# A hand-scheduled attention layer on one core: the loop over pairs of tiles written out, mask and counts read in place

## The chip, the cores and the metric

The kernel runs on one core of a Trainium2 chip. The metric is the device time of one launch in microseconds (us), the median of several runs. The core's engines are named as the profile names them: PE (TensorE matmuls, with PEld for its weight loads), DVE (VectorE), ACT (ScalarE), POOL (GpSimd) and SP (SyncE, which here issues most of the transfers). They run their own instruction streams and meet only at semaphores.

## The reference, cut to what matters

The input `x` holds 4 x 1024 ids from 0 to 167. Every token is a row of one small table, so keys and values exist once per id, and attention over 1024 positions becomes attention over 168 ids that are weighted by how often each id occurs up to the query's position.

```python
h = softmax(table, axis=1)[x]                     # 168 x 512 table, x: 4 x 1024
a = layernorm(h)
q, k, v = a @ Wq.T, a @ Wk.T, a @ Wv.T            # 16 heads of 32
scores = where(causal, -inf, q @ k.T / sqrt(32))
h = h + (softmax(scores) @ v) @ Wp.T
a = layernorm(h)
scale = mean(abs(weight)); w_t = clip(round(weight / scale), -1, 1)
out = h + a @ (w_t * scale).T + bias
```

## The kernel before, in words

The 4096 tokens are 32 tiles of 128 queries, and two tiles make a pair (16 pairs). A preparation builds the key and value tables by id, and for each tile two arrays of 128 x 168: `count` (f32), how often each id has occurred up to each query, and `mask` (bf16), which is -1e30 where that count is zero. All 32 tiles of both stay in SBUF: `count` is filled by ACT ahead of the loop, `mask` by DVE in four parts, the last of them in pair 2.

The loop over pairs follows. A pair has 12 slots, written j = 0 to 11. In each slot one group of three heads (every sixth group has one head) enters a software pipeline: PE makes the scores of the group (`sc`, line 926). DVE adds the mask and takes the maximum (line 738, one instruction for each head, with a small read of the result after it). ACT takes the exponential into `W` (537). POOL multiplies it by the counts into `WC` (417 and 419). Three slots after the scores PE transposes that product (941, 942), ACT copies it out of PSUM (520), and one slot later PE multiplies it with the values (960, 964).

Behind the attention a tile goes through a tail that runs beside the groups of later tiles, six slots apart for the two tiles of a pair. DVE divides by the sum (765, 768). PE turns the tile (969), ACT and DVE split the result into two f16 parts (545, 776), and PE projects it with `wp` (986). DVE adds the residual into `h2` (786), takes the statistics (792, 795, 798), POOL makes the reciprocal root (435), and DVE normalises into `xn` (805). PE turns it (969 again), it is split again (550, 812), and PE multiplies it with the ternary weight (986). DVE writes the result `y` (820), and SP stores it (330). The turn of one tile writes the same PSUM bank `tl` from which line 820 of the tile before reads, so PE's wait on `out_ready` stands in front of the turn:

```python
pe.wait_ge(s_o, nkey(q, s) * 2 + 2)
wait(pe, s_out, nkey(q, s, -1))
turn(o32, s).then_inc(s_ot, 1)
```

With slots counted from 0 for the first tile of a pair and from 6 for the second, DVE's order is: slot 4: maximum of the group, copy of the mask, 765, 768, 786. Slot 5: maximum of the group of one head, 792, 795, 798, 820. Slot 6: maximum, copy of the counts, 805. PE's turn of the attention's output stands at the end of slots 0 and 6, the turn of `xn` at the end of slots 1 and 7. POOL's order is: slot 3: counts into a group, bias into `tbl` (449), and the fetch of the next residual rows (377). Slots 4 and 5: counts into a group each, and then 435.

Each engine's stream is written as the function `body(p)`. Pairs 0 to 2 are written out (`PEELED = 3`, so p is a Python number), pairs 3 to 14 are an on-chip loop (`Fori`, where p is a register), and pair 15 and two more calls, which only drain the pipeline, are written out again. Since the loop's body is one piece of code for all pairs, line 738 and lines 417 and 419 read two small buffers at fixed addresses, `mask_now` and `count_now`. DVE fills the slot of the next tile from `mask` in slots 4 and 10 (line 712), and that of the counts in slots 0 and 6 (756).

Of the kernel before, what the change touches and what calls it, by code (L numbers as in the profile page):

```python
# [24 lines left out]
def lm_tower_kernel(nc, ids, table, wq_t, wk_t, wv_t, wp_t, wf_t, bias, out, probs_dram):  # L25
# [43 lines left out]
    PEELED = 3  # L69
# [3 lines left out]
    with ctx:  # L73
# [68 lines left out]
        mask_now = sb("mask_now", [P, 2, T], BF16)  # L142
# [5 lines left out]
        count_now = sb("count_now", [P, 2, T], F32)  # L148
# [43 lines left out]
        s_av, s_now, s_mnow = sem("attended"), sem("count_now_set"), sem("mask_now_set")  # L192
# [10 lines left out]
        def known(p):  # L203
            return p.__class__ is int

        def group_behind(p, j, lag):

            back = (j - lag) // SLOTS
            q, jj = p + back, (j - lag) % SLOTS
            if known(p) and not 0 <= q < PAIRS:  # L210
                return None
            return q, jj

        def tile_behind(p, j, at):

            if (j - at) % NG:
                return None
            d = (j - at) // NG
            q, s = p + d // 2, d % 2
            if known(p) and not 0 <= q < PAIRS:  # L220
                return None
            return q, s
# [7 lines left out]
        def wait(eng, s, value):  # L230

            if not known(value) or value > 0:
                eng.wait_ge(s, value)
# [15 lines left out]
        def ring_index(p, kind, i):  # L249

            if known(p) and p < 0:
                return i
            at = uses.index((kind, i))
            if known(p) and p >= PAIRS - 1:
# [4 lines left out]
        def ring_bank(kind, i):  # L259
            return (GU - LT + uses.index((kind, i))) % 2  # L260
# [6 lines left out]
        def bank_at(p, kind, i):  # L267

            if known(p):
                return ring[ring_index(p, kind, i) % 2]  # L270
            return ring[ring_bank(kind, i)]
# [4 lines left out]
        def _(sp):  # L276
# [43 lines left out]
            def body(p):  # L320
                for j in range(SLOTS):
                    if not known(p) or p < PAIRS - 1:
                        for u in units_after(j):

                            sp.wait_ge(s_ring_out, ring_index(p, "g", u) + 1)
                            spread(p, u)
                    if (t := tile_behind(p, j, OUT_AT)) is not None:
                        q, s = t
                        sp.wait_ge(s_out, nkey(q, s, 1))
                        sp.dma_start(out_rows[bass.ds(q * (2 * P) + s * P, P), :], y[:, s, :]).then_inc(s_store[s], 16)  # L330

            for p in range(PEELED):
                body(p)
            with sp.Fori(PEELED, PAIRS - 1) as p:
                body(p)
            body(PAIRS - 1)
            body(PAIRS)
            body(PAIRS + 1)
# [4 lines left out]
        def _(pool):  # L343
# [27 lines left out]
            def fetch_ids(q, s):  # L371

                nc.gpsimd.tensor_copy(prow_id[:, s:s + 1], ids_col[:, bass.ds(q * 2 + s, 1)]).then_inc(s_pid, 1)
# [33 lines left out]
            def weight(q, jj):  # L407
# [4 lines left out]
                if not known(q) or gkey(q, jj) >= NW:  # L412
                    pool.wait_ge(s_ring_in, ring_of_group(q + (jj - NW) // SLOTS, (jj - NW) % SLOTS) + 1)
                w, c = W[:, jj % NW, 0:n, :], count_now[:, jj // NG:jj // NG + 1, :]
# [7 lines left out]
            def body(p):  # L422
                for j in range(SLOTS):

                    if (t := group_behind(p, j, LW)) is not None:
                        q, jj = t
                        if jj % NG == 0:
                            pool.wait_ge(s_now, nkey(q, jj // NG, 1))
# [9 lines left out]
                    if (t := tile_behind(p, j, B_AT)) is not None:  # L438
                        q, s = t
                        more = not known(q) or q < PAIRS - 1  # L440
# [12 lines left out]
            for p in range(PEELED):  # L453
                body(p)
            with pool.Fori(PEELED, PAIRS - 1) as p:
                body(p)
            body(PAIRS - 1)
            body(PAIRS)
            body(PAIRS + 1)

        @block.scalar
        def _(act):
# [48 lines left out]
            def body(p):  # L511
                for j in range(SLOTS):
# [10 lines left out]
                    if not known(p) or p < PAIRS - 1:  # L523
# [6 lines left out]
                    if group_behind(p, j, 0) is not None:  # L530
# [3 lines left out]
                        if not known(p) or gkey(p, j) >= NW:  # L534
# [17 lines left out]
            for p in range(PEELED):  # L552
                body(p)
            with act.Fori(PEELED, PAIRS - 1) as p:
                body(p)
            body(PAIRS - 1)
            body(PAIRS)
            body(PAIRS + 1)

        @block.vector  # L560
        def _(dve):
# [146 lines left out]
            scores_out = dve.alloc_register("scores_out")  # L708
# [6 lines left out]
            dve.wait_ge(s_mask, 1)  # L715
            copy_mask(0, 0)
            dve.wait_ge(s_mnow, 1)

            def body(p):
                for j in range(SLOTS):  # L720

                    if group_behind(p, j, 0) is not None:
                        n = len(heads[j % NG])


                        if j % NG == 0:
                            wait(dve, s_mnow, nkey(p, j // NG, 1))
                        if known(p):
# [13 lines left out]
                    if known(p) and (p, j) == WP_AT:  # L742
                        prepare_wp()
                    if known(p) and (p, j) in MASK_AT:
# [34 lines left out]
                    if (t := tile_behind(p, j, N_AT)) is not None:  # L779
# [3 lines left out]
                        if known(q) and q == 0:  # L783
# [39 lines left out]
            for p in range(PEELED):  # L823
                body(p)
            dve.reg_mov(scores_out, PEELED * SLOTS)
            with dve.Fori(PEELED, PAIRS - 1) as p:
                body(p)
            body(PAIRS - 1)
            body(PAIRS)
            body(PAIRS + 1)  # L830

        @block.tensor
        def _(pe):
# [59 lines left out]
            def gather(pair, u, bank, step):  # L893
# [4 lines left out]
                                      oh_row[:, kc, bass.ds(pair * (2 * P), 2 * P)], start=(kc == 0), stop=(kc == 1))  # L898
# [31 lines left out]
            def transposes(p, j):  # L930
# [4 lines left out]
                if known(p) and gkey(q, jj) == 0:  # L935
# [8 lines left out]
            def attend(q, jj, step):  # L944
# [4 lines left out]
                if step == 0:  # L949
                    pe.wait_ge(s_ring_out, ring_of_group(q, jj) + 1)  # L950
                    if known(q) and gkey(q, jj) == 0:
# [24 lines left out]
            def project(q, s, passes, which, step, ready, done, made_once):  # L976


                for k, i in enumerate(which):
                    if i is not None and k * STEPS // len(which) == step:  # L980
                        if i == 0:
                            pe.wait_ge(ready, nkey(q, s, 1))
                            if known(q) and q == 0:
# [8 lines left out]
            def body(p):  # L992
                for j in range(SLOTS):
# [6 lines left out]
                    for step in range(STEPS):  # L1000
                        if (t := group_behind(p, j, LA)) is not None:
                            attend(*t, step)
                        if not known(p) or p < PAIRS - 1:
# [20 lines left out]
            for p in range(PEELED):  # L1024
                body(p)
            with pe.Fori(PEELED, PAIRS - 1) as p:
                body(p)
            body(PAIRS - 1)
            body(PAIRS)
            body(PAIRS + 1)  # L1030
# [27 lines left out]
```

## Time and profile before

| what | before |
|---|---|
| median of 3 runs | 580.48 us (579.32 to 581.62) |
| profiled execution: span from first to last instruction | 575.1 us |
| what lies around the span, against the median | 5.4 us (4.2 to 6.5) |
| mean granted clock of TensorE | 0.934 of full |
| PE busy | 514.5 us (89%) |
| DVE busy | 451.3 us (78%) |
| POOL busy | 353.7 us (62%) |
| ACT busy | 337.7 us (59%) |

The profile describes one execution, and it gives that execution's span alone, without what lies around it. The last row of times is therefore the difference to the median of the other runs. Busy time of PE depends on the granted clock: at half clock (1.2 GHz instead of 2.4) the same matmul counts up to twice as long.

### The profile page before, as it was taken

The numbers are of one execution on the slowest core, as the hardware profiler recorded it, in microseconds if no ns is written. First come the engines' busy times: TensorE is split into PE (matmuls) and PEld (weight loads), VectorE is DVE, ScalarE is ACT, GpSimd is POOL, SyncE is SP. The second block draws the span as 40 slices with busy tenths as digits, with TensorE's granted clock in tenths as the row PEclk, the third lists the DMA queues.
The fourth block names the chain that finished last, engine by engine and source line by source line (L and its number), as shares of the span: only waits on it lengthen the run. The fifth ranks groups of instructions, "written<-read, shape, count | busy, mean of one in ns | idle before, by whom it ended". The sixth has DMA issues, their size and how long they took to land.

```text
span 575.1 us, 14307 instructions
## 1 busy us (share of the span) xinstructions
PE 514.5 (89%) x3878; PEld 417.5 (73%) x3878; DVE 451.3 (78%) x1543; ACT 337.7 (59%) x877; POOL 353.7 (62%) x540
## 2 busy tenths in 40 slices
PE   1984899989898989989898989899998989898985
PEld 0621888878787878878787878788787888786851
DVE  6965587898888886878789877878788878788653
ACT  2164487757575756657575746566576757475620
POOL 4232477767676766767576756667676747676731
PEclk9998599999999988989899979999899979899887
DMA  8914030313131312213131313122231313131010
GB/s 242 368 24 103 9 74 19 95 55 92 48 101 36 94 52 62 66 49 91 42 91 55 91 36 82 60 67 64 59 86 41 87 54 92 36 86 62 20 56 36
DMA packets 53785, 42.93 MB, mean 75 GB/s; under 512 B 11602, under 2 KB 44370, under 8 KB 53634
## 3 DMA queue, kind: packets, MB, share of 16 engines
q1 hardware_dynamic: 51010, 34.01, 21.1%
q0 software_dynamic: 2752, 8.65, 5.5%
q8 instruction: 11, 0.18, 0.1%
q14 instruction: 12, 0.10, 0.1%
HBM read 16.35 MB, written 8.73 MB: 44 GB/s over the span
## 4 chain that ended last, share of the span: by engine, by line
PE 66%; DVE 19%; issue 6%; SPq 3%; POOL 2%; DMA 1%; ACT 1%; DVEq 0%; POOLq 0%; ACTq 0%
PE tl L986 18%; PE av L960 11%; PE ring L941 8%; DVE mask_now L712 7%; PE av L964 6%; PE sc L926 6%; PE tl L969 6%; PE ring L896 5%; PE ring L942 3%; DVE sc L738 2%; DVE wv L820 2%; DVE wv L786 2%; SPq L307 2%; DVE st L792 1%; PE av L872 1%
## 5 line engine op out<-in xcount | busy, mean ns | idle before, releaser
L417 POOL TENSOR_TENSOR WC<-W,count_now 128x384 f32<-128x384 f32 x192 | 174.2, 907 | 125.0 <-ACT W L537 101.8
L738 DVE CUSTOM_DVE_ANT_0 sc<-sc,mask_now,down 128x168 f32<-128x168 f32 x512 | 176.3, 396 | 82.1 <-PE sc L926 81.5
L537 ACT ACTIVATE W<-sc,nb 128x168 f32<-128x168 f32 x512 | 172.9, 416 | 79.2 <-DVE nb L738 75.7
L986 PE MATMUL tl<-ids_row,oh_sum 128*128 128x512 f16 x640 | 192.7, 386 | 1.7 <-DVE oh_sum L812 1.4
L960 PEld LDWEIGHTS av<-v_a,WT 128*128 128x128 f32 x1024 | 157.4, 203 | 12.7 <-ACT WT L520 1.3
L960 PE MATMUL av<-v_a,WT 128*128 128x33 f32 x1024 | 150.8, 255 | 0.9 <-DMA v_rest<-v_b 0.9
L520 ACT COPY WT<-ring 128x512 f32<-128x512 f32 x192 | 109.4, 570 | 44.4 <-PE ring L942 43.3
L941 PE MATMUL ring<-ident,WC 128*128 128x128 f32 x512 | 94.1, 288 | 0.3 <-ACT WT L520 0.2
L986 PEld LDWEIGHTS tl<-ids_row,oh_sum 128*128 128x128 f16 x640 | 70.7, 120 | 21.5 <-issue 3.5
L926 PE MATMUL sc<-kstack,q 128*128 128x168 f16 x512 | 73.0, 248 | 7.9 <-DMA q<-qx 6.9
L419 POOL TENSOR_TENSOR WC<-W,count_now 128x120 f32<-128x120 f32 x192 | 80.0, 417 | 0.0
L964 PE MATMUL av<-v_rest,WT 120*128 120x99 f32 (+1 forms) x384 | 79.2, 289 | 0.0
L964 PEld LDWEIGHTS av<-v_rest,WT 120*128 120x128 f32 (+1 forms) x384 | 65.5, 198 | 18.3 <-issue 13.3
L969 PE MATMUL tl<-ident,wk 128*128 128x128 f32 x256 | 44.4, 301 | 31.3 <-DVE wv L820 28.0
L738 DVE DVE_READ_ACCUMULATOR2_ANT nb<- 128x1 f32 x512 | 72.2, 141 | 0.0
L896 PE MATMUL ring<-oh_row,qstack 128*128 (+1 forms) x240 | 68.9, 292 | 0.0
L499 ACT CAST qx<-ring 128x512 f16<-128x512 f32 x60 | 35.4, 590 | 56.9 <-PE ring L896 56.0
L926 PEld LDWEIGHTS sc<-kstack,q 128*128 128x128 f16 x512 | 48.8, 104 | 25.0 <-issue 7.7
L941 PEld LDWEIGHTS ring<-ident,WC 128*128 128x128 f32 x512 | 60.0, 149 | 6.2 <-issue 0.9
L712 DVE COPY mask_now<-mask 128x168 bf16 (+1 forms) x32 | 64.1, 2002 | 0.0
L969 PEld LDWEIGHTS tl<-ident,wk 128*128 128x128 f32 x256 | 33.4, 160 | 34.7 <-issue 30.4
L942 PE MATMUL ring<-ident,WC 128*120 128x128 f32 x192 | 55.2, 287 | 0.0
(109 smaller groups left out, 531.0 us busy)
## 6 DMA issues: line engine op xcount, KB each, us to landing
q<-qx SPq DMA_DIRECT2D x256, 64.0 KB, 2.1
out<-wv SPq DMA_DIRECT2D x32, 256.0 KB, 2.0
ids_row<-ids SPq DMA_DIRECT2D x1, 2048.0 KB, 9.9
wk<-wk_t SPq DMA_DIRECT2D x1, 1024.0 KB, 8.5
wq<-wq_t SPq DMA_DIRECT2D x1, 1024.0 KB, 12.4
wv<-wv_t SPq DMA_DIRECT2D x1, 1024.0 KB, 15.3
wp<-wp_t SPq DMA_DIRECT2D x1, 1024.0 KB, 12.5
wf<-wf_t SPq DMA_DIRECT2D x1, 1024.0 KB, 14.6
```

What stands on the lines that cost most here:

```text
L417: nc.gpsimd.tensor_tensor(wide, w[:, :, 0:P], c[:, :, 0:P].to_broadcast([P, n, P]), ALU.mult).then_inc(s_weighted, 1)
L520: nc.scalar.copy(WT[:, jj % NWT, 0:used // P, :], bank_at(p, "t", j)[:, 0:used].rearrange("p (a i) -> p a i", i=P)).then_inc(s_ring_out, 1)
L537: ex = nc.scalar.activation(W[:, j % NW, a, :], sc[j % 2][:, a * T:a * T + T], ACT.Exp, bias=nb[:, j % 4, a:a + 1], scale=-1.0)
L712: nc.vector.tensor_copy(mask_now[:, s % 2:s % 2 + 1, :], mask[:, bass.ds(q * 2 + s, 1), :]).then_inc(s_mnow, 1)
L738: mx = nc.vector.tensor_tensor_reduce(scored, scored, m, down[:, 0:1], -NEG, ALU.add, ALU.min, nb[:, j % 4, a:a + 1])
L896: mm = nc.tensor.matmul(bank[:, v * 2 * P:(v + 1) * 2 * P], qstack[:, kc, UH * u + 2 * v:UH * u + 2 * v + 2, :, :].rearrange("p h r d -> p ...
L926: mm = nc.tensor.matmul(sc[j % 2][:, a * T:a * T + T], q4[:, h, s * P:s * P + P], kstack[:, h, :], start=True, stop=True, skip_group_check ...
L941: nc.tensor.transpose(bank[:, a * P:a * P + P], w[:, a * P:a * P + P], ident[:])
L960: nc.tensor.matmul(av[b][:, at:at + V1], WT[:, jj % NWT, step, :], v_a[:, h, :], start=(h in (0, HB0)), stop=False, skip_group_check=True)
L964: nc.tensor.matmul(av[b][:, at:at + n * V1], WT[0:n * TB, jj % NWT, n, :], v_rest[0:n * TB, g, 0:n * V1], start=False, stop=(g in (NG // 2 ...
L969: mm = nc.tensor.transpose(tl[s][:, c * P:c * P + P], src[:, s, c * P:c * P + P], ident[:])
L986: mm = nc.tensor.matmul(tl[s][:], a[:, s, c, :], b[:, c, :], start=(i == 0), stop=(i == len(passes) - 1))
```

## The change

All pairs are written out on every engine: the `Fori` loops go, and with them the register arithmetic for addresses and for the values that the waits compare with. The two buffers `mask_now` and `count_now` go, and with them the 32 copies of line 712 and the 32 copies of line 756, and the semaphores between these copies and their readers. Line 738 reads `mask[:, tile, :]`, and lines 417 and 419 read `count[:, tile, :]`. In place of the removed waits DVE waits for the part of `mask` that its tile lies in, and POOL for the half of `count`, both filled in the preparation or in the first three pairs.

```diff
-        mask_now = sb("mask_now", [P, 2, T], BF16)
-        count_now = sb("count_now", [P, 2, T], F32)
...
-                w, c = W[:, jj % NW, 0:n, :], count_now[:, jj // NG:jj // NG + 1, :]
+                w, c = W[:, jj % NW, 0:n, :], count[:, nkey(q, jj // NG):nkey(q, jj // NG, 1), :]
...
-                            pool.wait_ge(s_now, nkey(q, jj // NG, 1))
+                            pool.wait_ge(s_cnt, 2 * TPB * (q // TPB + 1))
...
-            def copy_mask(q, s):
-
-                nc.vector.tensor_copy(mask_now[:, s % 2:s % 2 + 1, :],
-                                      mask[:, bass.ds(q * 2 + s, 1), :]).then_inc(s_mnow, 1)
...
+                        tile = nkey(p, j // NG)
                         if j % NG == 0:
-                            wait(dve, s_mnow, nkey(p, j // NG, 1))
-                        if known(p):
-                            dve.wait_ge(s_score, gkey(p, j, 1))
-                        else:
-
-                            dve.reg_add(scores_out, scores_out, 1)
-                            dve.wait_ge(s_down, 1)
-                            dve.wait_ge(s_score, scores_out)
-                        m = mask_now[:, j // NG, :]
+                            dve.wait_ge(s_mask, tile // TPB + 1)
+                        dve.wait_ge(s_score, gkey(p, j, 1))
+                        m = mask[:, tile, :]
...
-                    if j % NG == NG - 2 and group_behind(p, j, -2) is not None:
-                        copy_mask(p, j // NG + 1)
-
-                    if j % NG == 0 and group_behind(p, j, 0) is not None:
-                        if not known(p) or p > 0:
-                            q, jj = p - 1, j + NG - 1
-                            dve.wait_ge(s_weighted, gkey(q, jj, 1) * 2)
-                        nc.vector.tensor_copy(count_now[:, j // NG:j // NG + 1, :],
-                                              count[:, bass.ds(p * 2 + j // NG, 1), :]).then_inc(s_now, 1)
...
-            for p in range(PEELED):
+            for p in range(PAIRS + 2):
                 body(p)
-            dve.reg_mov(scores_out, PEELED * SLOTS)
-            with dve.Fori(PEELED, PAIRS - 1) as p:
-                body(p)
-            body(PAIRS - 1)
-            body(PAIRS)
-            body(PAIRS + 1)
```

The last piece stands on each of the five engines in the same form (the lines with `scores_out` on DVE alone).

The first place is DVE's stream in slots 4 and 5 of a pair inside the loop, from the last maximum of slot 4 to line 820, on which PE's turn waits. `ISA` and `REGISTER_ALU` rows work on registers, except those with names of tiles, which are the maxima. Before:

```order
L738 ISA sc,nb<-sc,mask_now,down 128x168
L738 ISA nb 128x1
L712 ISA
L712 COPY mask_now<-mask 128x168
L763 REGISTER_ALU
L765 RECIPROCAL rden<-av 128x7 [waits attended]
L766 REGISTER_ALU
L768 TENSOR_TENSOR wk<-av,rden 128x224 [waits oT_psum,rden_set]
L782 ISA [waits h_psum]
L786 SCALAR_TENSOR_TENSOR wv<-tl,down,lnt 128x512 [waits h2b_ready,prow_in0]
...
L233 REGISTER_ALU [waits h2b_ready,y_psum]
L820 SCALAR_TENSOR_TENSOR wv<-tl,thr,tbl 128x512 [waits stored1]
```

The same stretch of the changed kernel, whose line numbers are lower (697 is the maximum, 714 to 735 are the former 765 to 786, and 769 is the former 820):

```order
L697 ISA sc,nb<-sc,mask,down 128x168
L697 ISA nb 128x1
L714 RECIPROCAL rden<-av 128x7 [waits attended]
L717 TENSOR_TENSOR wk<-av,rden 128x224 [waits oT_psum,rden_set]
L735 SCALAR_TENSOR_TENSOR wv<-tl,down,lnt 128x512 [waits h2b_ready,prow_in0,h_psum]
...
L769 SCALAR_TENSOR_TENSOR wv<-tl,thr,tbl 128x512 [waits stored1,h2b_ready,y_psum]
```

The copy and the register rows are gone, everything else keeps its order, and the maximum names `mask` as its input.

The second place is POOL's stream at the change from one tile to the next (slots 5 and 6), from the reciprocal root to the first group of the new tile. Before:

```order
L435 TENSOR_TENSOR rstd<-vs,neg_half 128x1 [waits xn_ready]
L410 REGISTER_ALU
L413 REGISTER_ALU [waits exp_ready]
L417 TENSOR_TENSOR WC<-W,count_now 128x128 [waits ring_filled]
L419 TENSOR_TENSOR WC<-W,count_now 128x40
L428 REGISTER_ALU
L410 REGISTER_ALU [waits count_now_set]
L413 REGISTER_ALU [waits exp_ready]
L417 TENSOR_TENSOR WC<-W,count_now 128x384 [waits ring_filled]
```

The same stretch of the changed kernel (its 419 is the former 435, its 401 and 403 the former 417 and 419):

```order
L419 TENSOR_TENSOR rstd<-vs,neg_half 128x1 [waits xn_ready,varscaled]
L401 TENSOR_TENSOR WC<-W,count 128x128 [waits ring_filled,exp_ready]
L403 TENSOR_TENSOR WC<-W,count 128x40
L401 TENSOR_TENSOR WC<-W,count 128x384 [waits ring_filled,exp_ready,count_set]
```

POOL's work keeps its order. The wait for DVE's copy became a wait for ACT's early filling of `count`.

## Rows read from the trace of the kernel before

**Rows 1.** The page, parts 1 and 2: busy time, and granted clock in 40 slices.
```profile
PE 514.5 (89%) x3878; PEld 417.5 (73%) x3878; DVE 451.3 (78%) x1543; ACT 337.7 (59%) x877; POOL 353.7 (62%) x540
...
PEclk9998599999999988989899979999899979899887
```

**Rows 2.** Waits of the span: engine, line, released by: us, times, longest.
```profile
PE tl L969 <- DVE wv L820: 28.0, 15, 2.2
```

**Rows 3.** Windows: length, busy us of PE, PEld, DVE, ACT, POOL, then PE's clock.
```profile
112.40:520.20 407.80, 382.92 (x3071) 321.88 (x3069) 335.51 (x1199) 259.83 (x677) 275.92 (x417) 0.95 0.25 67
...
172.80:203.20 30.40, 28.45 (x237) 23.56 (x236) 25.97 (x94) 19.84 (x53) 21.23 (x33) 1.00 0.26 69
203.20:236.00 32.80, 30.88 (x237) 26.23 (x236) 25.32 (x93) 20.23 (x53) 21.13 (x33) 0.90 0.24 64
213.20:220.00 6.80, 6.80 (x40) 6.54 (x41) 4.02 (x22) 4.24 (x11) 2.53 (x5) 0.55 0.14 48
...
530.30:537.20 6.90, 6.86 (x37) 6.58 (x38) 4.60 (x22) 4.29 (x12) 2.96 (x5) 0.54 0.10 39
```

**Rows 4.** The chain that ended last, in one pair: start, length, what.
```profile
206.78 2.89 DVE mask_now L712
...
212.27 0.76 DVE wv L820
...
213.17 1.08 PE tl L969 x4
```

**Rows 5.** Timeline of that pair, POOL and DVE around the copy of the mask.
```profile
206.16 1.05 POOL L377 DMA_INDIRECT lnt<-probs_by_id,prow_id  x1 [0.16 <-issue]
...
206.64 3.03 DVE L712 COPY mask_now<-mask 128x168 bf16 x1
...
208.60 0.99 POOL L417 TENSOR_TENSOR WC<-W,count_now 128x384 f32<-128x384 f32 x1
```

**Rows 6.** Timeline: slots 5 to 6, then 11 to 0, of that pair.
```profile
208.18 0.23 PE L926 MATMUL sc<-kstack,q 128*128 128x168 f16 x1
...
210.80 0.44 PE L964 MATMUL av<-v_rest,WT 120*128 120x99 f32 x2
...
227.50 0.24 PE L926 MATMUL sc<-kstack,q 128*128 128x168 f16 x1
...
229.32 0.75 DVE L820 SCALAR_TENSOR_TENSOR wv<-tl,thr,tbl 128x512 f32<-128x512 f32 x1
...
230.73 0.60 PE L969 MATMUL tl<-ident,wk 128*128 128x128 f32 x4
```

**Rows 7.** By line: L712, L805 (ns: minimum, median, longest), L756 (busy us, mean).
```profile
L712 DVE COPY mask_now<-mask x32: 200/1670/3120, 50.4 to 523.5; 128x168 bf16 x24, 128x168 bf16<-128x168 bf16 x8
...
L805 DVE TENSOR_SCALAR wk<-wv,mv,rstd x32: 533/540/1487, 92.6 to 564.6; 128x512 f32<-128x512 f32 x32
...
L756 DVE COPY count_now<-count 128x168 f32 (+1 forms) x32 | 8.8, 274 | 0.0
```

**Rows 8.** Timeline: the last waits of PE's turn, and L805 in the drain.
```profile
530.34 1.09 PE L969 MATMUL tl<-ident,wk 128*128 128x128 f32 x4 [2.15 <-DVE wv L820]
...
555.64 0.63 PE L969 MATMUL tl<-ident,wk 128*128 128x128 f32 x4 [1.12 <-DVE wv L820]
...
555.43 1.25 POOL L449 TENSOR_TENSOR tbl<-wv,bias_b 128x512 f32<-128x512 f32 x1
...
555.49 1.49 DVE L805 TENSOR_SCALAR wk<-wv,mv,rstd 128x512 f32<-128x512 f32 x1
```

**Rows 9.** L805 and PE's turn of its result, in a pair inside the loop.
```profile
183.65 0.54 DVE L805 TENSOR_SCALAR wk<-wv,mv,rstd 128x512 f32<-128x512 f32 x1
...
184.98 0.60 PE L969 MATMUL tl<-ident,wk 128*128 128x128 f32 x4
```

**Rows 10.** Transfers, 112 to 172 us: packets, MB, share; KB each, us to landing.
```profile
q8 instruction: 4, 0.07, 0.5%
...
q<-qx SPq DMA_DIRECT2D x32, 64.0 KB, 2.1
```

More of the change, by code:

```diff
@@ L68, in lm_tower_kernel @@
     G_AT = (7, 9, 10, 11)
-    PEELED = 3
     INV_SQRT = float(HD) ** -0.5
@@ L209, in group_behind @@
             q, jj = p + back, (j - lag) % SLOTS
-            if known(p) and not 0 <= q < PAIRS:
+            if not 0 <= q < PAIRS:
                 return None
@@ L219, in tile_behind @@
             q, s = p + d // 2, d % 2
-            if known(p) and not 0 <= q < PAIRS:
+            if not 0 <= q < PAIRS:
                 return None
@@ L230, in wait @@
         def wait(eng, s, value):
-            if not known(value) or value > 0:
+            if value > 0:
                 eng.wait_ge(s, value)
@@ L321, in body @@
                 for j in range(SLOTS):
-                    if not known(p) or p < PAIRS - 1:
+                    if p < PAIRS - 1:
                         for u in units_after(j):
@@ L439, in body @@
                         q, s = t
-                        more = not known(q) or q < PAIRS - 1
+                        more = q < PAIRS - 1
                         pool.wait_ge(s_h2, nkey(q, s, 1))
@@ L451, in body @@
                             fetch(s)
-            for p in range(PEELED):
+            for p in range(PAIRS + 2):
                 body(p)
[L455 to L459, printed above, removed]
         @block.scalar
@@ L521, in body @@
                             "p (a i) -> p a i", i=P)).then_inc(s_ring_out, 1)
-                    if not known(p) or p < PAIRS - 1:
+                    if p < PAIRS - 1:
                         for u in units_after(j):
@@ L550, in body @@
                         nc.scalar.copy(x_hi[:, s], tl[s][:].rearrange("p (c i) -> p c i", c=KC)).then_inc(s_xhi, 1)
-            for p in range(PEELED):
+            for p in range(PAIRS + 2):
                 body(p)
[L554 to L558, printed above, removed]
         @block.vector
@@ L782, in body @@
                         dve.wait_ge(s_prow[s], q * 16 + 16)
-                        if known(q) and q == 0:
+                        if q == 0:
                             dve.wait_ge(s_down, 2)
@@ L897, in gather @@
                                       qstack[:, kc, UH * u + 2 * v:UH * u + 2 * v + 2, :, :].rearrange("p h r d -> p (h r d)"),
-                                      oh_row[:, kc, bass.ds(pair * (2 * P), 2 * P)], start=(kc == 0), stop=(kc == 1))
+                                      oh_row[:, kc, pair * (2 * P):(pair + 1) * (2 * P)], start=(kc == 0), stop=(kc == 1))
                 if step == 3:
@@ L934, in transposes @@
                 pe.wait_ge(s_ring_out, e - 1)
-                if known(p) and gkey(q, jj) == 0:
+                if gkey(q, jj) == 0:
                     pe.wait_ge(s_va, 2)
@@ L950, in attend @@
                     pe.wait_ge(s_ring_out, ring_of_group(q, jj) + 1)
-                    if known(q) and gkey(q, jj) == 0:
+                    if gkey(q, jj) == 0:
                         pe.wait_ge(s_va, 2)
@@ L982, in project @@
                             pe.wait_ge(ready, nkey(q, s, 1))
-                            if known(q) and q == 0:
+                            if q == 0:
                                 pe.wait_ge(made_once, 1)
@@ L1002, in body @@
                             attend(*t, step)
-                        if not known(p) or p < PAIRS - 1:
+                        if p < PAIRS - 1:
                             for u in units_after(j):
@@ L1022, in body @@
                         turn(xn, s).then_inc(s_xt, 1)
-            for p in range(PEELED):
+            for p in range(PAIRS + 2):
                 body(p)
[L1026 to L1030, printed above, removed]
 def kernel(x, L0_tok_catid_time_matrix, L0_attn_Wq, L0_attn_Wk, L0_attn_Wv, L0_attn_Wp, L0_ffn_weight, L0_ffn_bias):
```

37 lines of the change are left out of this document (11 added, 26 removed).

## Prediction

> **What bounds the kernel now.** I read the page first. PE is busy for 89% of the span, DVE for 78%, POOL and ACT for around 60%, and the granted clock of PE stands at full in the middle of the run only for part of the time: its row falls to 8 or 7 again and again [rows 1]. So there are two questions: what keeps a busy PE from being busy all the time, and what lets its clock fall.
>
> The waits answer the first. Between the start and the drain PE waits for one thing only, line 820 on DVE, 28.0 us in 15 times [rows 2]. One of the 15 lies in the drain, at 555.64, and is 1.12 us long [rows 8]. The other 14 come once in each pair, the last at 530.34, and sum to 28.0 - 1.1 = 26.9 us, so 1.92 us each.
>
> The windows answer the second. A pair without a fall of the clock takes 30.40 us, of which PE is busy for 28.45; the next one takes 32.80 us, and its mean clock is 0.90 [rows 3]. The slow part of it follows the wait directly: from 213.2 to 220.0 the mean clock is 0.55, that is, nearly all of this stretch ran at 1.2 GHz [rows 3]. The clock does not fall after every such wait (172.8 to 203.2 has one and is at 1.00), but in the steady part I find no fall without one.
>
> The chain that ended last says why line 820 is late: at 206.78 it runs through the copy of the mask for 2.89 us, then through DVE's work of slots 4 and 5 to line 820, which ends at 213.03, and from there to PE's turn at 213.17 [rows 4]. The copy itself is small. Its shortest instance takes 0.20 us, yet the longest takes 3.12 [rows 7]. In the pair of the chain it starts at 206.64 and ends at 209.67, while POOL has a transfer's issue and then two multiplications by the counts to do, the second of which ends at 209.59 [rows 5]. The copy gets through when POOL comes to the end of it.
>
> The Trainium skill, "SBUF — State Buffer", section "Who interferes with whom", says that DVE's copies can use a port pair that they share with GpSimd, and that whoever starts first holds it for the whole instruction. By that rule the copy would wait for the rest of one POOL instruction. The trace agrees that they shut each other out, and differs on how long: 3.03 us is more than any single POOL instruction around it. By the rule's own measure, at most 1.05 us and the copy's 0.20, line 820 would come 1.8 us earlier than it does and nearly all of the stall that I count below would not exist; the measured one decides.
>
> **The change part by part.**
>
> *The copies of the mask go* (32, with a median of 1.67 us [rows 7], but only those of slot 4 reach PE). With the copy's 3.03 us [rows 5] out of DVE's order, the question is what is late next at PE's turn. In slots 11 to 0 the same work runs with a copy of only 0.99 us, which ends before the group's scores arrive: scores start at 227.50, line 820 ends at 229.32 + 0.75 = 230.07, so 2.57 us behind them, and PE's turn at 230.73 does not wait [rows 6]. Put into slots 5 to 6: the scores start at 208.18, line 820 ends at 208.18 + 2.57 = 210.75, and the handover takes 213.17 - 213.03 = 0.14 us [rows 4], so PE may turn at 210.89. PE has its other work of the slot done at 210.80 + 0.44 = 211.24 [rows 6]. That leaves 0.35 us of room, and the wait of 1.92 us falls to nothing. If I am wrong about DVE by more than the room, say by twice it, each turn waits for 0.35 us, and 14 of them cost 5 us.
>
> Behind the turn nothing gets tighter: the groups that follow meet the same engines in the same order, with DVE a few tenths of a microsecond earlier, relative to the turn, than it is now. DVE, ACT and POOL are busy for 26.0, 19.8 and 21.2 us of a pair [rows 3], DVE with the copies in it, and the new length of a pair is above all of these.
>
> *The clock.* With no wait of this kind I expect 1.00 through the steady part. PE then needs its 28.45 us for a pair [rows 3]. From 112.40 to 520.20 lie 13 pairs: 13 x 28.45 = 369.9 instead of 407.8, a gain of 37.9 us. Some 24.7 of it are the waits (26.9 less the last one, 2.15) and the other 13.2 are the clock. The last wait, at 530.34, takes 2.15 us [rows 8], and a slow stretch of 6.90 us at clock 0.54 follows it [rows 3]. I price that stretch at what a like one costs, 32.80 - 30.40 = 2.4 us. Together 4.5 us.
>
> *The copies of the counts go* (32, 8.8 us in all [rows 7]). They lie in slots 0 and 6 behind the maximum and ahead of line 805, which is late for nobody now: it ends at 184.19, and PE turns its result at 184.98 [rows 9]. POOL's wait for them goes too, and POOL has 9 us to spare in each pair. Nothing on PE's path: 0, and at most the same few tenths as room.
>
> *Loops, register arithmetic, waits.* In the chain the register rows sit between DVE's instructions on the very stretch that now leaves the path, so they count as nothing more. The sources of lines 738, 417 and 419 change their address and not their shape: 0.
>
> *Straight code must be fetched.* From 112 to 172 us, about two pairs, in which the last written-out pair ahead of the loop runs and the loop's code is brought in, one instruction queue brought in 4 packets, 0.07 MB, which took 0.5% of 16 engines' 60 us, or 1.2 us each [rows 10]. PE shows no wait there that isn't line 820. I take 0. It is the case with the largest possible loss, so it is a rival below.
>
> **Sum.** 37.9 + 4.5 = 42.4 us off the span of 575.1, which leaves 532.7. The runs' median is 5.4 us above that span, which I keep: 538 us.
>
> **The rivals.**
>
> *The wait moves to line 805.* It is a tensor-scalar from SBUF to SBUF, and it can be shut out by POOL as the copy is: in the drain it took 1.49 us instead of 0.54, beside line 449 on POOL [rows 7, 8]. That is 0.95 us late against 184.98 - 184.19 = 0.79 us of room [rows 9], so at this price PE would lose 0.16 us in each of 28 turns, 4.5 us. If it took over the copy's 2.83 us of waiting, PE would lose 2.0 us in each pair, as it does now, and the clock would fall as now: no gain at all, 580. Against it: its median is 0.540 us over all 32, so in the loop it isn't shut out, and the next large group on POOL has to wait for the maximum that DVE makes just ahead of 805. Middle of the two ends: 560.
>
> *Another short wait, and the clock goes on falling.* PE then gains only the waits: 26.9 us, or 554. For it: the room of 0.35 us is thin. Against it: pairs at 1.00 despite 1.92 us of waiting.
>
> *Exposed fetches, the case on the other side.* Over the 407.8 us two fetches for each pair are some 24 on PE more than the loop needs. If PE stood for each of them, it would lose 24 x 1.2 = 29 us, and with a whole transfer's time to landing, 2.1 us as for `q` [rows 10], 50 us: 567 to 588. It ends slower than before from 42.4 / 24 = 1.8 us for each fetch. Against it: the written-out pairs at the start run without a wait for code.
>
> *The change takes away nothing that counts.* The stall would have another cause behind the copy, such as the projection's end: 580. Against it: the chain passes through the copy itself.
>
> **Chances.** Forecast 0.74 (531 to 545 by the room at the turn, one slow stretch more or less, and the 4.2 to 6.5 us around the span); wait at 805 0.10; clock goes on falling 0.08; fetches 0.05; nothing 0.03. For 8 in 10 I take 530 to 556, which adds the case of the clock and the cheap half of line 805. Half a per cent, 2.9 us, is about what a measurement of this kernel can tell from no change. Faster by more than that: 0.74 + 0.09 + 0.08 + 0.02 = 0.93. Within it 0.03, slower 0.04.
>
> **What would show it.** PE's wait for the former line 820 should be gone between 120 and 500 us, PE's clock should stand at 1.00 from the third pair to the drain, a pair should take 28.4 to 28.6 us, and DVE should be busy for some 60 us less (32 x 1.67 + 8.8 = 62). POOL's two multiplications should keep their length. If the wait is gone and pairs still take over 29 us, the clock or a fetch has taken its place, and the windows will tell which. I am wrong if the new wait at PE's turn is a DVE instruction that POOL shuts out.

## The result, and the profile after

The changed kernel takes 522.96 us (median of 4 runs, 522.67 to 523.08), the kernel before in the same comparison 579.9 us (574.65 to 581.62). The ratio is 0.909, with a 95% interval of 0.9016 to 0.9164. The forecast was 538.0 us, with a range of 530 to 556: the direction was right, but the gain was forecast as 42 us and measured as 57, and the time lies 15.0 us below the forecast and 7.0 us below the range.

In the new file the lines have moved: the maximum is 697 (it was 738), the line on which PE's turn waited is 769 (820), the turn is 912 (969), the normalisation is 754 (805), POOL's multiplications are 401 and 403 (417 and 419), the projection that marks a pair is 929 (986), and PE's transposes of the product are 884 (941).

The page of the profile after, its parts 1, 2, 3 and 4. They answer to [rows 1] and [rows 10]:

```profile
span 521.4 us, 12567 instructions
...
PE 488.6 (94%) x3878; PEld 395.7 (76%) x3878; DVE 386.7 (74%) x1479; ACT 336.4 (65%) x877; POOL 358.7 (69%) x540
...
PEclk9998579999999999999999999999999999999988
...
q8 instruction: 32, 0.52, 0.4%
...
PE 85%; issue 4%; SPq 4%; DVE 3%; POOL 2%; ACT 1%; DMA 1%; POOLq 0%; ACTq 0%; DVEq 0%
```

PE's row of busy share is up from 89% to 94% although PE is busy for 25.9 us less. The clock's row, which dipped again and again before, holds at 9 from the seventh slice to the drain. DVE is busy for 64.6 us less, and the chain that ended last is PE's own work for 85% of the span.

Windows of the kernel after (length, busy us of PE, PEld, DVE, ACT, POOL, then PE's clock): the 13 pairs, the drain, one pair, and a piece of the start. They answer to [rows 3]:

```profile
111.20:472.10 360.90, 360.78 (x3070) 304.58 (x3068) 276.94 (x1145) 258.53 (x677) 278.86 (x417) 1.00 0.30 77
472.10:521.40 49.30, 40.23 (x263) 27.34 (x260) 29.85 (x88) 17.33 (x42) 24.42 (x35) 0.93 0.12 44
...
277.72:305.45 27.73, 27.73 (x237) 23.43 (x236) 21.28 (x89) 19.88 (x53) 21.43 (x33) 1.00 0.30 77
60.00:80.00 20.00, 19.37 (x139) 18.52 (x140) 11.23 (x48) 12.43 (x34) 11.81 (x18) 0.74 0.17 34
```

Over 13 pairs PE is busy for all but 0.12 us, at full clock. A pair takes 27.73 or 27.74 us, except the one at 249.90 (27.82) and the one at 361.20 (28.01). Before, the same 13 pairs took 407.80 us.

The wait of PE's turn after, in the waits of the span. Then, by line, the turns of the 13 pairs, those of the drain, and DVE's normalisation in the 13 pairs (busy us, mean ns, idle us before them). They answer to [rows 2, 7]:

```profile
PE tl L912 <- DVE wv L769: 1.1, 1, 1.1
```

```profile
L912 PE MATMUL tl<-ident,wk 128*128 128x128 f32 x208 | 31.3, 272 | 0.0
...
L912 PE MATMUL tl<-ident,wk 128*128 128x128 f32 x28 | 4.6, 290 | 4.3 <-DVE wk L754 3.2 <-DVE wv L769 1.1
...
L754 DVE TENSOR_SCALAR wk<-wv,mv,rstd 128x512 f32<-128x512 f32 x26 | 15.5, 597 | 0.0
```

In 13 pairs PE is never idle ahead of a turn. Of 28.0 us in 15 waits for the former line 820, the one in the drain is left, 1.1 us.

The timeline of slots 5 and 6 after, which answers to [rows 6], first in the pair of the window above:

```profile
282.74 0.23 PE L869 MATMUL sc<-kstack,q 128*128 128x168 f16 x1
...
284.45 0.75 DVE L769 SCALAR_TENSOR_TENSOR wv<-tl,thr,tbl 128x512 f32<-128x512 f32 x1
...
285.36 0.44 PE L907 MATMUL av<-v_rest,WT 120*128 120x99 f32 x2
...
285.64 0.60 PE L912 MATMUL tl<-ident,wk 128*128 128x128 f32 x4
```

Line 769 ends at 284.45 + 0.75 = 285.20. With the handover of 0.14 us the turn could begin at 285.34, and it begins at 285.64, directly behind PE's own work. The room is 0.30 us, where the forecast had 0.35, and in twelve of the 13 pairs it is 0.30 to 0.33. The pair at 249.90 is the exception:

```profile
256.76 0.15 DVE L747 TENSOR_SCALAR vs<-mv 128x1 f32<-128x1 f32 x1 [0.27 <-DVE mv L744]
256.89 0.75 DVE L769 SCALAR_TENSOR_TENSOR wv<-tl,thr,tbl 128x512 f32<-128x512 f32 x1
...
257.82 0.60 PE L912 MATMUL tl<-ident,wk 128*128 128x128 f32 x4
```

There DVE stood idle for 0.27 us ahead of line 747 (0.03 in the other pair), and 0.04 us of room were left. What held it up was not found out.

### The profile page after: what moved, and what is told of

The parts are those of the page before. It is cut to its first block, busy times and chain, and to the rows that moved or that the text cites. A ratio compares the mean times of both kernels' runs of the same rounds, so it can differ in the third digit from the quotient of the medians.

```text
span 521.4 us, 12567 instructions
## 1 busy us (share of the span) xinstructions
PE 488.6 (94%) x3878; PEld 395.7 (76%) x3878; DVE 386.7 (74%) x1479; ACT 336.4 (65%) x877; POOL 358.7 (69%) x540
## 4 chain that ended last, share of the span: by engine, by line
PE 85%; issue 4%; SPq 4%; DVE 3%; POOL 2%; ACT 1%; DMA 1%; POOLq 0%; ACTq 0%; DVEq 0%
PE tl L929 25%; PE av L903 16%; PE ring L884 10%; PE av L907 9%; PE sc L869 7%; PE ring L839 5%; PE tl L912 5%; PE ring L885 4%; SPq L296 2%; PE sc L823 1%; PE av L815 1%; SPq L285 1%; DMA tbl<-table 1%; DVE sc L697 0%; POOL lnt L361 0%
## 5 line engine op out<-in xcount | busy, mean ns | idle before, releaser
L697 DVE CUSTOM_DVE_ANT_0 sc<-sc,mask,down 128x168 f32<-128x168 f32 x512 | 176.4, 396 | 92.3 <-PE sc L869 91.5
L401 POOL TENSOR_TENSOR WC<-W,count 128x384 f32<-128x384 f32 x192 | 175.9, 916 | 95.3 <-ACT W L516 65.1
L903 PEld LDWEIGHTS av<-v_a,WT 128*128 128x128 f32 x1024 | 149.7, 194 | 11.9 <-ACT WT L499 1.2
L903 PE MATMUL av<-v_a,WT 128*128 128x33 f32 x1024 | 144.6, 249 | 0.9 <-DMA v_rest<-v_b 0.9
L884 PE MATMUL ring<-ident,WC 128*128 128x128 f32 x512 | 89.7, 278 | 1.0 <-POOL WC L403 0.9
L403 POOL TENSOR_TENSOR WC<-W,count 128x120 f32<-128x120 f32 x192 | 83.4, 434 | 0.0
L839 PE MATMUL ring<-oh_row,qstack 128*128 128x256 f16 x240 | 64.8, 277 | 0.0
L361 POOL DMA_INDIRECT lnt<-probs_by_id,prow_id x32 | 35.1, 1098 | 16.8 <-DMA probs_by_id<-probs 11.6
L433 POOL TENSOR_TENSOR tbl<-wv,bias_b 128x512 f32<-128x512 f32 x32 | 40.6, 1270 | 4.2
L912 PE MATMUL tl<-ident,wk 128*128 128x128 f32 x256 | 38.9, 274 | 4.3 <-DVE wk L754 3.2
```

What stands on the lines that cost most here:

```text
L401: nc.gpsimd.tensor_tensor(wide, w[:, :, 0:P], c[:, :, 0:P].to_broadcast([P, n, P]), ALU.mult).then_inc(s_weighted, 1)
L403: nc.gpsimd.tensor_tensor(rest, w[:, :, P:T], c[:, :, P:T].to_broadcast([P, n, TB]), ALU.mult).then_inc(s_weighted, 1)
L697: mx = nc.vector.tensor_tensor_reduce(scored, scored, m, down[:, 0:1], -NEG, ALU.add, ALU.min, nb[:, j % 4, a:a + 1])
L839: mm = nc.tensor.matmul(bank[:, v * 2 * P:(v + 1) * 2 * P], qstack[:, kc, UH * u + 2 * v:UH * u + 2 * v + 2, :, :].rearrange("p h r d -> p ...
L884: nc.tensor.transpose(bank[:, a * P:a * P + P], w[:, a * P:a * P + P], ident[:])
L903: nc.tensor.matmul(av[b][:, at:at + V1], WT[:, jj % NWT, step, :], v_a[:, h, :], start=(h in (0, HB0)), stop=False, skip_group_check=True)
```

## The experiments

The experiments ask three things: is it the copy in slot 4, by its place, that made the stall; what does the loop itself cost; and where are the 15 us that the forecast missed.

### The kernel before, once more

No edit. It is run for the time around its span and for the length of its pairs.

> The kernel before, unchanged, for its spans and clocks. If its time varies with how often the clock of PE falls, each run's time should lie a constant 1.6 to 1.8 us above its span, as it does for the changed kernel, and longer spans should go with lower mean clocks. If the 5.4 us that the prediction added really lie around the span of this kernel, time less span should be 4 to 6 us.

577.93 us (median of 10 runs, 569.05 to 586.69), ratio 0.9967 (0.9894 to 1.0039) to the kernel before in the same comparison. The profiled execution took 576.45 us with a span of 574.7: 1.75 us around the span, as for the kernel after (523.08 - 521.4 = 1.7). So the 5.4 us that the forecast carried along were not around the span. They are the distance between one profiled execution and a median whose runs scatter. The pairs take 30.40 us (once), 31.31 to 31.88 (eight) or 32.83 to 32.99 (four). The wait of the turn, as in [rows 2], then windows of a pair of each kind, as in [rows 3]:

```profile
PE tl L969 <- DVE wv L820: 26.0, 14, 1.9
```

```profile
111.72:143.05 31.33, 29.66 (x237) 25.06 (x236) 25.73 (x93) 20.19 (x53) 21.05 (x33) 0.95 0.26 68
174.78:207.61 32.83, 30.90 (x237) 26.21 (x236) 25.45 (x94) 20.34 (x53) 21.23 (x33) 0.90 0.24 64
...
400.30:430.70 30.40, 28.43 (x237) 23.56 (x236) 25.96 (x94) 19.86 (x53) 21.24 (x33) 1.00 0.26 69
```

The longer a pair, the lower its mean clock: 1.00, 0.95, 0.90. The stall is in all of them, and how much of the pair behind it runs at 1.2 GHz changes from pair to pair. I take the scatter of the runs to be this one, since the kernel after, without it, spreads over 0.4 us; a profile of every run would have to show it.

The turn waited 14 times here and not 15. In the last pair, behind these windows, the copy of the mask took its 0.20 us, and the turn did not wait:

```profile
529.53 1.05 POOL L377 DMA_INDIRECT lnt<-probs_by_id,prow_id  x1 [0.16 <-PE ring L942]
...
529.85 0.20 DVE L712 COPY mask_now<-mask 128x168 bf16<-128x168 bf16 x1
```

### All pairs written out, both copies kept

```diff
-            for p in range(PEELED):
+            for p in range(PAIRS + 2):
                 body(p)
-            with dve.Fori(PEELED, PAIRS - 1) as p:
-                body(p)
...
```

The same edit stands on all five engines; `mask_now`, `count_now` and their copies on DVE stay.

> All pairs written out, both copies stay on DVE. Theory A: PE's wait behind the copy stays at 1.6 to 1.9 us in each pair, a pair without a fall of the clock takes 30.0 to 30.4 us, time 565 to 580. Theory B: a pair without a fall takes 29.7 us, and the time is some 8 us below that of before. If the loops were the main cost, 530.

576.44 us (median of 10 runs, 552.03 to 582.47; eight of them lie between 572 and 583, among the 569 to 591 us of the kernel before); no ratio was formed from runs this far apart. The runs of 563.85 and 552.03 us would fit more pairs in which the copy gets through, at about 3.5 us each (see below), but neither was profiled. The pairs take 31.20 to 32.99 us, except one. That one is an experiment that the kernel made by itself. The wait of the turn, then the timeline of the copy in slot 4 (here line 696) in two pairs, then the windows of these two pairs:

```profile
PE tl L947 <- DVE wv L804: 24.2, 14, 2.1
```

```profile
400.79 1.05 POOL L372 DMA_INDIRECT lnt<-probs_by_id,prow_id  x1 [0.16 <-issue]
401.35 2.94 DVE L696 COPY mask_now<-mask 128x168 bf16<-128x168 bf16 x1
401.87 1.01 POOL L412 TENSOR_TENSOR WC<-W,count_now 128x384 f32<-128x384 f32 x1
402.83 0.44 POOL L414 TENSOR_TENSOR WC<-W,count_now 128x120 f32<-128x120 f32 x1
403.23 0.99 POOL L412 TENSOR_TENSOR WC<-W,count_now 128x384 f32<-128x384 f32 x1
...
432.32 1.05 POOL L372 DMA_INDIRECT lnt<-probs_by_id,prow_id  x1 [0.17 <-issue]
432.61 0.20 DVE L696 COPY mask_now<-mask 128x168 bf16<-128x168 bf16 x1
```

```profile
397.98:429.25 31.27, 29.61 (x237) 25.12 (x236) 25.85 (x93) 19.93 (x53) 20.96 (x33) 0.95 0.25 69
429.25:456.98 27.73, 27.73 (x237) 23.43 (x236) 23.06 (x93) 19.74 (x53) 21.26 (x33) 1.00 0.28 77
```

At 401.35 the copy takes 2.94 us and the pair 31.27. At 432.61 the same copy takes 0.20 us, PE's turn doesn't wait, and the pair takes 27.73, which is the length that the kernel after has in every pair. In this execution the straight code alone gives nothing, and the slow copy in slot 4, with the clock that falls behind it, decides about 3.5 us of a pair.

### The loop kept, the copies of the mask on ACT

```diff
+                    if not (known(p) and p < PEELED) and j % NG == NG - 2 and group_behind(p, j, -2) is not None:
+                        q, s = p, j // NG + 1
+                        act.wait_ge(s_mask, 4)
+                        nc.scalar.copy(mask_now[:, s % 2:s % 2 + 1, :],
+                                       mask[:, bass.ds(q * 2 + s, 1), :]).then_inc(s_mnow, 1)
...
-                    if j % NG == NG - 2 and group_behind(p, j, -2) is not None:
+                    if known(p) and p < PEELED and j % NG == NG - 2:
```

From pair 3 on ACT makes the copies, behind its exponential of slots 4 and 10. In the first three pairs DVE still makes them; the copies of the counts stay on DVE.

> The loop stays, the copies of the counts stay on DVE, and from pair 3 on ACT makes the copy of the mask in place of DVE. Theory A (the gain is the wait of PE behind the copy, and what that wait draws after it): pairs in the loop of 27.7 us at clock 1.00, time 524 to 529, one wait left in pair 2. Theory B (the part of the gain that the prediction missed, 0.7 us for each pair, is the loop's own register arithmetic and branches): pairs of 28.4 us, time 532 to 537.

534.51 us (532.56 to 536.08), ratio 0.9267 (0.9192 to 0.9342). The turn waits twice in all (2.8 us), once in a pair that still has DVE's copies and once in the drain. From pair 3 on a pair takes 28.21 or 28.22 us at full clock. From 580.47 us, the kernel before in the same comparison, that is 46 us. So the copies on DVE, not the loop, carried most of the 57 us. The one fall of the clock inside the pairs lies in the pair with the one wait (0.95; the twelve others are at 1.00). But a pair is 0.48 us longer than 27.74, close to the 28.4 us (532 to 537 us in all) that were expected if the loop's own work was what the forecast had missed.

### ACT's copies in straight code, and ACT's copies where it idles

Two kernels split these 0.48 us. The first is the one above with all pairs written out. The second keeps the loop and moves ACT's copies to places where ACT waits anyway, the start of slot 4 and, in slot 10, ahead of its wait for the gathered queries (the cut is against the first kernel with ACT's copies):

```diff
+                    if j == NG - 2:
+                        copy_mask(p, j)
...
+                    if j == 2 * NG - 2:
+                        copy_mask(p, j)
...
-                    if not (known(p) and p < PEELED) and j % NG == NG - 2 and group_behind(p, j, -2) is not None:
```

> All pairs written out, copies of the counts on DVE, and from pair 3 on ACT copies the mask at the same place in its order as in the looped kernel with copies on ACT (behind the exponentials of slots 4 and 10), whose pairs took 28.22 us. If the loop costs those 0.48 us over the changed kernel's 27.74, pairs here take 27.74. If ACT's copy costs them, because it stands ahead of ACT's next copy out of PSUM, for which PE's transposes in slot 0 wait, pairs here take 28.2 as well.

> The loop stays, and ACT copies the mask where it would sit idle: at the start of slot 4, and in slot 10 ahead of its wait for the gathered queries. If the loop costs 0.48 us for each pair, pairs of 28.2 us and 532 to 536 us in all. If it was the place of ACT's copy, pairs of 27.7 to 27.8 us, 526 to 529, that is the changed kernel plus the one wait of pair 2, whose copies stay on DVE.

The straight one takes 531.05 us (530.07 to 533.38), ratio 0.9138 (0.9072 to 0.9203); the loop with copies in idle places 530.34 us (527.89 to 533.98), ratio 0.9137 (0.9057 to 0.9218). Each was expected to bring either 27.7 or 28.2 us for a pair, and both lie between. Here are the pieces of the chain in one pair: the mark of the pair, then PE's transposes of the product in slots 8 and 0. First the kernel after:

```profile
305.45 1.29 PE tl L929 x6
...
316.36 0.11 PE ring L884
...
326.72 0.36 PE ring L884 x3
```

The straight kernel with ACT's copies:

```profile
259.84 1.30 PE tl L970 x6
...
270.75 0.11 PE ring L925
...
281.12 0.03 issue
281.15 0.55 PE ring L925 x3
```

The loop with ACT's copies in idle places:

```profile
283.39 1.29 PE tl L999 x6
...
294.30 0.26 PE ring L954
...
304.82 0.45 PE ring L954 x3
```

The straight one loses 0.03 + 0.55 - 0.36 = 0.22 us in slot 0 and nothing in slot 8: its pair is 27.97. The loop loses 0.15 in slot 8 and 0.09 in slot 0: its pair is 27.99. The first kernel with ACT's copies has both, 28.22 = 27.74 + 0.23 + 0.25. The 0.23 belongs to the place of ACT's copy, which stands ahead of a move out of PSUM that PE waits for. The timeline of the straight kernel shows it:

```profile
308.23 0.35 ACT L534 COPY mask_now<-mask 128x168 bf16<-128x168 bf16 x1
...
308.45 0.62 ACT L510 COPY WT<-ring 128x512 f32<-128x512 f32 x1
...
309.12 0.31 PEld L925 LDWEIGHTS ring<-ident,WC 128*128 128x128 f32 x3 [0.24 <-ACT WT L510]
```

The 0.25 goes with the loop: the first kernel and the straight one differ in nothing else (28.22 - 27.97). In slots 5 and 6 the loop kernels' DVE reaches each step some 0.1 to 0.2 us later behind the mark than the straight ones' (the statistics of line 792 5.72 us behind it instead of 5.61, the last read of a maximum 8.50 instead of 8.33), ACT's exponential comes at 8.76 instead of 8.51, and POOL's product reaches PE late. Which register instructions make up this delay was not taken apart.

The times of the two kernels hold more than that. Their first three pairs still have DVE's copies, and the pair from the first mark on takes 31.47 us in the loop kernel with copies in idle places, 3.7 more than 27.74. With its first mark 0.8 us later and 12 pairs at 0.25 us that makes 7.5 us, against spans of 528.7 and 521.4, 7.3 apart.

### The copies of the counts alone

```diff
-                w, c = W[:, jj % NW, 0:n, :], count[:, nkey(q, jj // NG):nkey(q, jj // NG, 1), :]
+                w, c = W[:, jj % NW, 0:n, :], count_now[:, jj // NG:jj // NG + 1, :]
...
+                        nc.vector.tensor_copy(count_now[:, j // NG:j // NG + 1, :],
+                                              count[:, bass.ds(p * 2 + j // NG, 1), :]).then_inc(s_now, 1)
```

> The changed kernel, but the counts are copied by DVE as before; the mask is read in place. Theory A: the copies lie where nobody waits for them, so within 2 us of the changed kernel, 522 to 525. The rival (POOL shuts these copies out too, now that DVE comes to them at another time): copies of 1 us or more, line 805's successor late, 530 to 550.

524.89 us (523.93 to 526.27), ratio 0.9095 (0.9025 to 0.9165). The copies cost DVE 10.7 us and the pairs nothing (13 of them take 360.8 us, 360.9 in the kernel after), and the higher time comes from the start. The group of the copies, then a pair and a piece of the start:

```profile
L734 DVE COPY count_now<-count 128x168 f32<-128x168 f32 x32 | 10.7, 335 | 0.0
```

```profile
60.00:80.00 20.00, 19.86 (x105) 18.68 (x104) 10.22 (x46) 10.29 (x28) 9.49 (x16) 0.50 0.09 20
393.25:420.99 27.74, 27.74 (x237) 23.45 (x236) 21.56 (x91) 19.89 (x53) 21.41 (x33) 1.00 0.29 77
```

From 60 to 80 us this execution ran at 1.2 GHz throughout (0.50), the kernel after at a mean of 0.74. Its first mark comes at 115.68 instead of 111.23.

### One more copy in slot 4, but out of PSUM

```diff
+        junk = sb("junk", [P, 2, T], BF16)
...
+                            if b == 1:
+                                nc.vector.tensor_copy(junk[:, s, :], av[1][:, 0:T])
```

It adds to the changed kernel 32 copies of 168 columns that nobody reads, in DVE's slots 4 and 10, one short instruction behind the place of the former copy.

> The changed kernel with a copy of the same 168 columns for each tile at the place of the former copy of the mask, but read from PSUM (av) and written to a buffer that nobody reads: the output stays as it was. If the copy's 3 us were a wait for POOL's use of SBUF that a copy from SBUF alone meets, this one takes 0.2 to 0.4 us, PE does not wait, 522 to 525. If any instruction at this place waits for 3 us (for a semaphore, or for DVE's own work in front), it takes 2 us or more and the time goes to 560 to 580.

523.71 us (522.8 to 528.63), ratio 0.9063 (0.8968 to 0.9158). Pairs take 27.73 or 27.74 us, but for two (27.89 and 27.98). All the copies' durations (minimum, median, longest in ns):

```profile
L719 DVE CAST junk<-av x32: 332/332/333, 75.9 to 499.6; 128x168 bf16<-128x168 f32 x32
```

Where a copy from SBUF takes 2.9 to 3.15 us, one from PSUM that begins 0.24 us later takes 0.33 us every time, while POOL is in the issue of its transfer as before. So not every instruction of DVE at this point is held up. The copy also reads f32 instead of bf16, so that it is PSUM alone that frees it is not shown.

The Trainium skill, "SBUF — State Buffer", section "Who interferes with whom", says that a DVE instruction with at most one SBUF input contends with GpSimd only in the modes that use the second port pair. This copy, which has no SBUF input, was never held up here (332 to 333 ns), and the trace agrees with that as far as it goes.

### The mask of a pair copied at once, in slot 10 and in slot 4

```diff
-                        m = mask[:, tile, :]
+                        m = mask_now[:, tile % 4, :]
...
+                    if j == 10 and p < PAIRS - 1:
+                        copy_masks(p + 1)
```

Straight code, counts read in place, and one copy of 336 columns for the next pair. The second kernel has `j == 4` in place of `j == 10`, and is otherwise the same.

> The changed kernel, but the mask of the next pair (both tiles in one copy of 336 columns) is copied by DVE in slot 10 and read from the copy. If only the place in slot 4 reaches PE: copies of 0.3 to 1.7 us, no wait of PE behind line 820's successor, 522 to 526. If a copy that POOL shuts out costs PE wherever it stands: a wait of 1 to 2 us in each pair, 550 to 580.

> The same single copy for a pair, in slot 4 instead of slot 10; nothing else differs from the kernel with the copy in slot 10. If the place is what counts: copies of 2.8 to 3.2 us, PE waits 1.7 to 2.1 us in each pair, the clock falls after some of these waits, 560 to 580. If the number of copies is what counts, as in slot 10.

In slot 10: 526.69 us (522.23 to 528.04), ratio 0.9068 (0.8978 to 0.9159), pairs of 27.73 or 27.74 us (one of 27.90), no wait at the turn; its first mark comes 4.7 us later than in the kernel after, which accounts for the higher time of its profiled execution (528.04 against 523.08). In slot 4: 569.19 us (566.81 to 571.12), ratio 0.9814 (0.9726 to 0.9902), pairs of 31.1 to 31.3 and of 32.6. The copies, in slot 10:

```profile
L687 DVE COPY mask_now<-mask x16: 244/1632/1821, 50.1 to 466.1; 128x336 bf16<-128x336 bf16 x16
```

The copies in slot 4, and the wait of the turn there:

```profile
L687 DVE COPY mask_now<-mask x16: 245/2980/3017, 50.1 to 493.6; 128x336 bf16<-128x336 bf16 x16
...
PE tl L924 <- DVE wv L781: 23.3, 14, 1.7
```

The same instruction, moved by six slots, costs 569.19 - 526.69 = 42.5 us. In slot 10 it is held up too (1.63 us for 0.24 us of work), and nobody is waiting.

## Where the prediction was right, and which of its steps failed

**Right: the cause.** That the copy of the mask in slot 4 makes line 820 late, and that PE's 14 turns wait for it, is shown from both sides: move a copy into slot 4 and the waits are back (23.3 us in 14 times), let one copy through in 0.20 us and that pair alone loses its wait (once in the straight kernel with both copies, once in the kernel before itself).

**Right: the clock.** It was to stand at 1.00 once the waits were gone. It does, over 360.90 us, and the one pair without the wait in the straight kernel with both copies has it too (1.00, between pairs at 0.95 and 0.90).

**Right: the room at the turn.** 0.35 us was forecast, and 0.30 to 0.33 us are there in twelve of the 13 pairs. Both ends of it moved: line 769 ends 2.46 us behind the start of the scores (285.20 - 282.74) instead of 2.57, and the turn begins 2.90 us behind it instead of 3.06, the modelled end of PE's last matmuls. That the room was thin shows in the one pair where 0.24 us more of idle time on DVE left 0.04 us.

**Wrong, and the step that failed: the term of the pair, 28.45 us.** It was read as what PE needs. A pair takes 27.74. Over 13 pairs that is 369.9 - 360.9 = 9.0 us, the largest part of the miss and enough by itself to carry the time out of the range (538.0 - 9.0 = 529.0 us): the forecast expected 28.4 to 28.6 us and kept no room for less. The step took the busy time of a pair that held a stall and ran in the loop. The pair of 30.40 us before, laid beside a pair after matmul by matmul, shows what that busy time held. The ends of the matmuls ahead of the wait were drawn out by 0.16 us. The turn behind it ran 0.03 us longer: the next scores follow its start after 183.25 - 182.79 = 0.46 us, and after 0.44 in the changed kernel. Slots 8, 0 and 2 ran 0.22, 0.09 and 0.19 us longer:

```profile
182.79 0.63 PE L969 MATMUL tl<-ident,wk 128*128 128x128 f32 x4 [1.93 <-DVE wv L820]
183.25 0.38 PE L926 MATMUL sc<-kstack,q 128*128 128x168 f16 x3
...
200.51 0.41 PE L960 MATMUL av<-v_a,WT 128*128 128x33 f32 x2
```

```profile
303.00 0.31 PE L903 MATMUL av<-v_a,WT 128*128 128x33 f32 x2
```

The two last lines are the same matmuls of slot 2, before and after. Together 0.16 + 0.03 + 0.22 + 0.09 + 0.19 = 0.69 us, against 28.45 - 27.74 = 0.71. Slots 8 and 0 are the places where the loop kernel with ACT's copies in idle places loses its 0.15 and 0.09 us, so 0.24 of these 0.31 us are put down to the loop, which the forecast set to 0. That kernel does not lose the 0.19 us of slot 2, so they came with the stall or with DVE's copies; which of the two was not taken apart.

**Wrong: the 5.4 us around the span.** It is 1.7 to 1.8 us in every execution whose time and span are both on record. That makes 3.7 us.

**Short: the drain and the start.** From the last mark to the end it was 575.1 - 520.2 = 54.9 us and is 49.3: 5.6 us less, where 4.5 were counted, which makes 1.1. The first mark comes at 111.2 instead of 112.4, another 1.2; the start itself was not forecast to change, and its clock differs between executions by more than that. 3.7 + 9.0 + 1.1 + 1.2 = 15.0 us.

**The terms at nothing.** Copies of the counts: right, the pairs are 27.74 with them. The other sources of the maximum and of POOL's multiplications: right, the maximum takes 396 ns as before, and the multiplications 916 and 434 ns (907 and 417). Loops and register arithmetic: wrong by about 0.25 x 13 = 3.2 us, within the 9.0 above; that it is the register arithmetic within the loop is not shown. Fetched code: right. The rival asked for 1.2 us on PE for each fetch; the instruction queue brought in 32 packets with 0.52 MB (11 with 0.18 MB before), and over 13 pairs PE was idle for 0.12 us in all.

**The other rivals.** Line 805 was the one with something to it: its median was 540 ns [rows 7] and its mean over 13 pairs is 597 now, because the instances of each pair's second tile take some 0.65 us. The room of 0.79 us covers that, and PE waits for it nowhere inside the pairs. The clock did not go on falling, and what the change removed did count. DVE's 64.6 us less came close to the forecast's 62 by luck: that sum took the mask's copies at their median, and their total on the page before is 64.1 us without the 8.8 of the counts. Records of DVE that overlap make up most of the difference.

## What to carry to other kernels

Busy time of an engine in a stretch that holds a stall is not its work: part of the stall, and of every other delay in it, is booked as busy, so look for one stretch without the stall, even in another kernel's trace, before pricing a pair. An instruction that needs 0.2 us can cost 3 us of a pair by its place alone; before removing a copy, try it six slots away, and look at what the other engine does beside it. And subtract a span from its own execution's time, never from a median.

## What the runs showed of the hardware that was not expected

Whether the copy in slot 4 gets through goes, as far as two cases tell, with some hundredths of a microsecond. Two copies took 0.20 us, and they began 0.29 us (straight code) and 0.31 us (kernel before, once more) behind the start of POOL's issue of a transfer. In the traces with copies on DVE the earliest that was held up began 0.35 us behind such a start. The copy at 401.35 began 0.56 us behind it and took 2.94 us, past the end of the issue and of three multiplications, to 404.29, 0.07 us behind the last of them (403.23 + 0.99 = 404.22). The others held up in slot 4 of that kernel took 2.93 to 3.15 us. One instruction of POOL does not explain this; why the copy doesn't get in between two of them, and what lets it through in the first case, stays open.

Between 60 and 80 us PE's granted clock differs from execution to execution (0.74 after, 0.50 with the counts copied and with the copy in slot 10), and the first mark moves with it, from 111 to almost 116 us. This is as large as several of the effects measured here, so kernels that are 2 us apart are better compared by their pairs than by their times.
